# Eight late units of p2 go into the mix's slots of an eight-core kernel, the mix hands over single PSUM banks, SyncE issues x1's stores and GpSimd gates all of p2

**Profiler page.** The page is one execution under the profiler, slowest core; times in us unless marked ns, Lnnn a source line. Parts: engine busy times, 40 slices in busy tenths (PEclk is TensorE's granted clock), DMA queues, the critical chain, the costliest instruction groups (busy, mean ns, idle before and its releaser), DMA issues.

```text
span 461.3 us, 10413 instructions; the slowest of 8 cores (452.2 to 461.3 us)
## 1 busy us (share of the span) xinstructions
PE 398.1 (86%) x3860; PEld 323.4 (70%) x3860; DVE 372.9 (81%) x940; ACT 266.7 (58%) x547; POOL 287.4 (62%) x247
## 2 busy tenths in 40 slices
PE   0687778995999879999999799898899998997993
PEld 0266558542355667778787699897798888997892
DVE  2899997895999753758877889189899997699795
ACT  0145754362556484677777535586577776234795
POOL 0599794240544739979950048057999990793496
PEclk9998699897999897999999999999899999999998
DMA  7999994179485443368677690176554423704975
GB/s 209 326 336 335 329 341 146 55 180 357 154 285 201 161 185 143 128 210 301 220 215 235 178 265 6 49 152 168 183 185 185 185 94 69 207 1 129 234 247 214
DMA packets 51817, 89.97 MB, mean 195 GB/s; under 512 B 35124, under 2 KB 35510, under 8 KB 45112
## 3 DMA queue, kind: packets, MB, share of 16 engines
q1 hardware_dynamic: 44856, 72.54, 50.4%
q10 hardware_dynamic: 6912, 16.78, 10.2%
HBM read 68.34 MB, written 20.97 MB: 194 GB/s over the span
## 4 chain that ended last, share of the span: by engine, by line
PE 53%; DVE 15%; DMA 8%; ACT 5%; issue 5%; POOL 3%; POOLq 0%; ACTq 0%; DVEq 0%
PE ps L641 16%; PE ps L666 12%; DVE arena L978 9%; PE ps L656 8%; PE ps L615 5%; PE ps L625 5%; DMA arena<-x 3%; PE ps L718 3%; POOL arena L588 2%; DMA arena<-z 2%; DMA arena<-x_cols 2%; DMA x_rows<-arena 1%; PE ps L784 1%; DVE arena L1052 1%; ACT arena L814 1%
## 5 line engine op out<-in xcount | busy, mean ns | idle before, releaser
L517 POOL TENSOR_TENSOR arena<-arena 128x512 f32<-128x512 f32 x126 | 156.0, 1257 | 131.2 <-DVE arena L996 67.5
L641 PE MATMUL ps<-arena 64*128 64x128 f32 x1536 | 118.2, 295 | 5.1 <-issue 2.5
L641 PEld LDWEIGHTS ps<-arena 64*128 64x128 f32 x1536 | 102.0, 200 | 12.0 <-issue 9.7
L822 ACT ACTIVATE arena<-ps 128x512 f32<-128x512 f32 x96 | 57.4, 598 | 52.7 <-PE ps L641 32.1
L814 ACT ACTIVATE arena<-ps 128x512 f32<-128x512 f32 x128 | 76.1, 597 | 4.0 <-PE ps L615 2.2
L1029 DVE TENSOR_TENSOR arena<-arena 128x512 f32<-128x512 f32 x73 | 72.4, 1001 | 4.9 <-POOL arena L517 4.8
L1047 DVE TENSOR_TENSOR arena<-ps,arena 128x512 f32<-128x512 f32 x76 | 51.7, 682 | 24.1 <-ACT arena L822 24.0
L718 PE MATMUL ps<-arena 128*128 128x512 f32 x128 | 59.6, 615 | 6.3 <-ACT arena L884 6.3
L978 DVE BATCH_NORM_STATS2 arena<-arena 128x6 f32<-128x128 f32 x256 | 53.6, 280 | 11.8 <-DMA arena<-z 11.7
L520 POOL TENSOR_TENSOR arena<-arena 128x512 f32<-128x512 f32 x55 | 59.2, 1077 | 4.3
L666 PE MATMUL ps<-arena 128*128 128x128 f32 x512 | 58.2, 276 | 2.5 <-DVE arena L1047 1.4
(11 more groups left out here) (126 smaller groups left out, 467.1 us busy)
## 6 DMA issues: line engine op xcount, KB each, us to landing
arena<-z SPq DMA_DIRECT2D x24, 1024.0 KB, 6.6
arena<-x SPq DMA_DIRECT2D x16, 1024.0 KB, 22.4
arena<-x_cols SPq DMA_DIRECT2D x12, 1024.0 KB, 6.0
x_cols<-arena ACTq DMA_DIRECT2D x16, 512.0 KB, 3.5
x_rows<-arena ACTq DMA_DIRECT2D x16, 256.0 KB, 3.9
sg_d<-arena ACTq DMA_DIRECT2D x16, 256.0 KB, 5.0
arena<-x_rows SPq DMA_DIRECT2D x4, 1024.0 KB, 7.2
arena<-x_cols SPq DMA_DIRECT2D x16, 256.0 KB, 6.9
```

Of the source, the lines that this page charges most:

```text
L517: pool.tensor_tensor(x, x, factor_ap(unit, shift_p, shift_3, shift_x), ALU.add).then_inc(shifted, 1)
L641: ins = pe.matmul(o, x, w, start=True, stop=True)
L822: act.activation(dst, src, ACT.Sigmoid).then_inc(sig, 1)
```

**Starting point.**

- median of 3 runs: 460.85 us (459.95 to 461.39)
- the profiled execution's own time: 463.07 us
- its span on the slowest core (core 4): 461.3 us
- spans of the eight cores: 452.2 to 461.3 us
- busy on core 4: PE 398.1 us (86%), DVE 372.9 (81%), POOL 287.4 (62%), ACT 266.7 (58%)
- mean granted TensorE clock of core 4: 0.957

**Reference program.**

```python
def _L1_conv_ref(z1, z2, z3, ...):
    a, b_, c = _ln(z1^T), _ln(z2^T), _ln(z3^T)         # over 64 channels
    z12 = _lin(a, l1) * sigmoid(_lin(a, g1))
    z13 = _lin(a, l2) * sigmoid(_lin(a, g2))
    p2  = _lin(b_, l3) * sigmoid(_lin(b_, g3))
    p3  = _lin(c, l4) * sigmoid(_lin(c, g4))
    t1 = einsum('bikc,bkjc->bijc', p2, z12)
    t2 = einsum('bikc,bjkc->bjic', p3, z13)
    z = sigmoid(_lin(a, g5)) * _lin(_ln(t1 + t2), l5)
    return elu(z)^T

x = x + _L0_conv_ref(_gn(x), fc_w, fc_b)               # the mix: a 16 x 16 matrix on windows of 4 x 4 pixels
x = x + _L1_conv_ref(_gn(x), z2, z3, ...)
```

**Patch.** The mix takes four PSUM banks instead of six, and each bank is handed over by itself (TensorE to VectorE to ScalarE to TensorE) instead of in pairs. In the freed banks 2 and 3 eight of p2's sixteen late units are turned and projected inside mix slots (turned in slots 3, 5, 15, 17, ..., 25, projected in the next one). The other eight come after the mix. All of p2's linear parts are now copied out by ScalarE and gated by GpSimd; VectorE gates none. x1's stores are issued by SyncE instead of ScalarE, with a semaphore for each of the two chunks that lie in the ring, and the loads of z2's chunks stand between them. The statistics of two z2 chunks move to earlier slots. No unit of z12 is turned between p2's units any more; VectorE shifts and scales three of z12's first eight units instead of two. ScalarE's square root for x1's norm comes after all of p2. Filler matmuls (`keep_clock`) are moved.

```diff
--- before.py
+++ after.py
@@ -241,7 +241,8 @@
         const_l, p_l = sem("constants_loaded"), [sem(f"chunk_loaded{s}") for s in range(RING + 1)]
         x_l = [sem(f"x_loaded{s}") for s in range(NXCHUNK)]
         s3_l = [sem(f"z3_stats_loaded{s}") for s in range(2)]
-        st_S, st_A, st_Z, st_B = (sem(f"x1_stored_from_{w}") for w in "SAZB")
+        st_A, st_Z, st_B = (sem(f"x1_stored_from_{w}") for w in "AZB")
+        st_S = [sem(f"x1_stored_from_S{s}") for s in range(len(X_S))]
         g5_st = [sem(f"gate5_stored{s}") for s in range(G5_BUFFERS)]
         up_xl, up_gl = ([sem(f"update_{w}_loaded{q}") for q in range(4)] for w in ("x1", "gate"))
         o_st = sem("out_stored")
@@ -284,9 +285,15 @@
         MIX_WB = [3, 2, 0, 1]
 
         GN_STATS = CHUNKS_SET // 2
-        MIX_STATS = {GN_STATS + 1: 13, GN_STATS + 2: 20, GN_STATS + 3: MIXSLOTS - 5}
-
-        BY_DVE = [UNITS_SET + e for e in (6, 7)]
+        MIX_STATS = {GN_STATS + 1: 12, GN_STATS + 2: 16, GN_STATS + 3: MIXSLOTS - 5}
+
+
+        MIX_TURNS = {m: UNITS_SET // 2 + n for n, m in enumerate((3, 5, *range(15, 27, 2)))}
+        MIX_PROJECTS = {m + 1: unit for m, unit in MIX_TURNS.items()}
+        AFTER_MIX = UNITS_SET // 2 + len(MIX_TURNS)
+        STORES_BEFORE = {GN_STATS + 1: 2, GN_STATS + 2: 3, GN_STATS + 3: 9}
+
+        BY_DVE = [UNITS_SET + e for e in (5, 6, 7)]
         DVE_SCALES = [UNITS_SET + e for e in range(12, UNITS_SET, 3)]
         DVE_LEAD = 3
 
@@ -297,8 +304,6 @@
         ROOT_3_AFTER, TURN_AFTER = 6, (8, 9)
 
 
-        LIN_UNITS = UNITS_SET // 2 + 4
-
         last_p2 = CHUNKS_SET - 1
         s_order = [0, 1, 2, 3, *(("x", k) for k in X_S), *range(4, last_p2), *range(CHUNKS_SET, 2 * CHUNKS_SET),
                    *(("z3", k) for k in range(Z3_IN_B, CHUNKS_SET)), *range(2 * CHUNKS_SET, 4 * CHUNKS_SET)]
@@ -334,6 +339,8 @@
 
         def slot_banks(g):
 
+            if g in MIX_PROJECTS.values() or g == AFTER_MIX:
+                return 2 * BANK, g
             if g < SLOT0[Z12]:
                 return (2 + 2 * (g % 2)) * BANK, g - 1
             first = max(s for s in SLOT0.values() if s <= g)
@@ -423,7 +430,7 @@
                     elif isinstance(before, tuple) and before[0] == "z3":
                         sp.wait_ge(s3_bn, before[1] + 1)
                     elif isinstance(before, tuple):
-                        sp.wait_ge(st_S, 32 * len(X_S))
+                        sp.wait_ge(st_S[X_S.index(before[1])], 32)
                     elif before is not None:
                         sp.wait_ge(turned, CHUNK_UNITS * (before + 1))
                     if isinstance(what, tuple):
@@ -465,8 +472,23 @@
                     load_x(k)
                 for k in X_S:
                     load(("x", k))
-                for n in range(4, CHUNKS_SET):
-                    load(n)
+                load(GN_STATS)
+
+                def store_x1(n):
+
+                    k = MIX_ORDER[n]
+                    wb, h0 = k // PER_WB, k % PER_WB * MIX_H
+                    stored = st_S[X_S.index(k)] if k in X_S else st_A if k in X_A else st_Z if k in X_Z else st_B
+                    sp.wait_ge(x1_r, 4 * (n + 1))
+                    sp.dma_start(x1_cols[:, (wb * ROWWIN + h0) * C:][:, 0:CHUNK // 2], xr[k][:, 0:CHUNK // 2]).then_inc(stored, 16)
+                    sp.dma_start(x1_rows[:, (wb * OWN_H + h0 // 2) * C:][:, 0:CHUNK // 4],
+                                 xr[k][:, CHUNK // 2:][:, 0:CHUNK // 4]).then_inc(stored, 16)
+
+                for n in range(NXCHUNK):
+                    for chunk in STORES_BEFORE:
+                        if n == STORES_BEFORE[chunk]:
+                            load(chunk)
+                    store_x1(n)
 
                 sp.wait_ge(st_A, 32 * len(X_A))
                 sp.wait_ge(st_Z, 32 * len(X_Z))
@@ -537,10 +559,16 @@
                         normalize(u + half // 2 - 2)
                     gate_copied(u)
 
-                for unit in range(half, UNITS_SET):
+                for unit in range(half, half + CHUNK_UNITS):
                     normalize(unit)
                 pool.wait_ge(st_A, 32 * len(X_A))
-                for u in range(half, LIN_UNITS):
+                gate_copied(half)
+                gate_copied(half + 1)
+                for unit in range(half + CHUNK_UNITS, UNITS_SET):
+                    normalize(unit)
+                    if half + CHUNK_UNITS + 1 <= unit < half + CHUNK_UNITS + 7:
+                        gate_copied(unit - CHUNK_UNITS + 1)
+                for u in range(AFTER_MIX, UNITS_SET):
                     gate_copied(u)
                 for unit in range(UNITS_SET, 4 * UNITS_SET):
                     if unit not in BY_DVE:
@@ -631,7 +659,7 @@
                     at, free = slot_banks(g)
                     pe.wait_ge(evac, unit + 1)
 
-                    wait(pe, lin_r if unit - 2 < LIN_UNITS else gated, free)
+                    wait(pe, lin_r if s == P2 else gated, free)
                     for t in range(UNIT):
                         for h in range(2):
                             half_rows = slice(h * C, (h + 1) * C)
@@ -708,35 +736,38 @@
                 for m in range(MIXSLOTS):
                     k, part = MIX_ORDER[m // 2], m % 2
                     pe.wait_ge(mixw_r, MIX_WB.index(k // PER_WB) + 1)
-                    if m == 2:
+                    if m == 1:
 
                         pe.wait_ge(bias_r, 1)
-                    wait(pe, x1_r, m - 2)
                     for b in range(2):
-                        at = (2 + 2 * (m % 3) + b) * BANK
+                        wait(pe, x1_r, 2 * (m - 2) + b + 1)
+                        at = (4 + 2 * (m % 2) + b) * BANK
                         x = xr[k][:, (2 * b + part) * BANK:(2 * b + part + 1) * BANK]
-                        ins = pe.matmul(ps[:, at:at + BANK], mix_w[k // PER_WB + WB // 2 * b], x, start=True, stop=True)
-                    ins.then_inc(mixed, 1)
-                    if MIXSLOTS - 10 <= m < MIXSLOTS - 2:
-                        keep_clock(2, 0)
+                        pe.matmul(ps[:, at:at + BANK], mix_w[k // PER_WB + WB // 2 * b], x, start=True, stop=True).then_inc(mixed, 1)
+                    if m in MIX_TURNS:
+                        turn(MIX_TURNS[m])
+                    if m in MIX_PROJECTS:
+                        project(MIX_PROJECTS[m])
                     if m >= MIXSLOTS - 2:
-                        turn(half + m - MIXSLOTS + 2)
-                pe.wait_ge(x1_r, MIXSLOTS - 2)
-                keep_clock(5, 7)
-
-                for u in range(half, UNITS_SET):
-                    turn(u + 2)
-                    if u < half + 2:
-
-                        pe.wait_ge(x1_r, MIXSLOTS - 1 + u - half)
+                        turn(AFTER_MIX + m - MIXSLOTS + 2)
+
+                for u in range(AFTER_MIX, UNITS_SET):
+                    if u == AFTER_MIX + 1:
+
+                        pe.wait_ge(x1_r, 2 * MIXSLOTS)
                     project(u)
-                    if u == half:
+                    if u + 2 < UNITS_SET:
+                        turn(u + 2)
+                    if u == AFTER_MIX + 2:
                         group_mean(gq[:, 0:WB], 3 * WB, 4)
-                    if u == half + 2:
+                    if u == AFTER_MIX + 5:
                         group_mean(gq[:, 0:WB], 4 * WB, 5)
-
-                for e in range(2, 8):
+                keep_clock(20, 7)
+
+                for e in range(8):
                     turn(UNITS_SET + e)
+                    if e < 5:
+                        keep_clock(3, 7)
                 for wb in range(WB // 2):
                     for e in range(8):
                         g = SLOT0[Z12] + wb * COLS // 2 + 2 * e
@@ -875,40 +906,42 @@
                 act.wait_ge(bias_r, 1)
                 for m in range(MIXSLOTS):
                     k, part = MIX_ORDER[m // 2], m % 2
-                    wb, h0 = k // PER_WB, k % PER_WB * MIX_H
+                    wb = k // PER_WB
                     to_cols, to_rows = xr[k][:, 0:CHUNK // 2], xr[k][:, CHUNK // 2:][:, 0:CHUNK // 4]
-                    act.wait_ge(m_bn, m + 1)
-                    at = (2 + 2 * (m % 3)) * BANK
+                    at = (4 + 2 * (m % 2)) * BANK
                     bias = [gq[:, 3 * WB + w:3 * WB + w + 1] for w in (wb, wb + WB // 2)]
-                    act.activation(to_cols[:, part * BANK:(part + 1) * BANK], ps[:, at:at + BANK], ACT.Identity, bias=bias[0])
+                    act.wait_ge(m_bn, 2 * m + 1)
+                    act.activation(to_cols[:, part * BANK:(part + 1) * BANK], ps[:, at:at + BANK], ACT.Identity, bias=bias[0]
+                                   ).then_inc(x1_r, 1)
+                    act.wait_ge(m_bn, 2 * m + 2)
                     act.activation(view(to_rows, part * BANK // 2, [[C, SLOT_H // 2], [1, C]]),
                                    view(ps, at + BANK, [[TILE, SLOT_H // 2], [1, C]]), ACT.Identity, bias=bias[1]
                                    ).then_inc(x1_r, 1)
```

(59 more changed lines are left out.)

**Predicted.** VectorE and, in slots 15 to 26, TensorE set the mix's pace; TensorE bounds z12. Winning 9 us behind the mix minus 6 lost in it nets 3 us, lasting to the end: 457.6 us, range 451.5 to 463.

**Effect.** Slower: a run takes 1.2% more time than it did.

The changed kernel takes 466.61 us (median of 4 runs, 466.04 to 467.56) against 460.5 us of the kernel before in the same comparison: a ratio of 1.012, 95% interval 1.007 to 1.017. By this ratio it is slower by about 5.5 us; the medians differ by 6.1.

A forecast was written before the change was run, and what follows sets the result against it.

The forecast's parts named there:

- 6 us lost in the mix: Mix: late units at 1.68 us each make TensorE set the pace in slots 15 to 26; ends about 6 us later.
- 9 us won behind it: From the mix's end to z12's first projection: 35 us instead of 43.9, with eight units there, 9 less.
- The step that failed first: Mix: 76 us summed by stretches, ending near 159.5, against an old mix running from 83.5 to 153.7 us.
- 6 to 8 us: Mix: stall of all engines on one z2 load, with the lower clock behind it; starting 4 us earlier removes most.
- The second step: Behind the mix: norm at about 21 us, GpSimd's five units 11, last turns and copies 3, together 35 us.
- the 21 of the prediction: Behind the mix: eight units, copies and norm work 16 us, table load, root and reciprocals 5; x1's norm at about 21.
- GpSimd's part with the turns behind it: Before z12's first projection: GpSimd's five units at 2 x 1.06 take 11 us, the last turns and copies 3.
- The tail risk named: Mix: two-slot buffer makes engines wait, 1 us in each of 12 slots, z2 still stalling: 467 us; slower 0.19.

**Why the prediction was wrong: the place that the units left was cheap, and the place that they went to was not.**

The forecast was 457.6 us, 3 us faster, by a sum of two terms: 6 us lost in the mix, 9 us won behind it. Measured on the mean of the cores it was 10.7 lost and 5.0 won, so both terms had the right sign and the wrong size, and the kernel is 1.2% slower (1.007 to 1.017).

**The main cause.** The eight units cost the mix far more than they were worth behind it. With them left out of the changed kernel's mix, on TensorE, ScalarE and in GpSimd's gate, the mix fell from 77.7 to 63.9 us and the kernel from 1.012 to 0.979 of the time before (0.975 to 0.984). Of these 13.8 us 2.9 are switches of ScalarE's table that the units bring, and 10.9 the units themselves: 1.36 us for each, of the 1.68 that a unit takes TensorE. They cost most of their time because TensorE had little to spare: its own 64 products took 58.4 us of the 64.8 us mix on one core before. VectorE's waits for TensorE in the mix rose on that core from 1.8 to 13.0 us. Behind the mix as many units were worth 5.0 us: z12 began 43.7 us after the mix's end with sixteen there (before) and 38.7 with eight. So 13.8 us were paid to win 5.0. Of the 13.8 us 3.1 came back inside the mix, which without any unit in it took 63.9 us in the changed arrangement and 67.0 in the old one, where VectorE waited 1.8 us for a z2 load on the mean of the cores; that leaves the 10.7 us.

Why so little was won behind the mix is in the traces. Before, TensorE's work on p2 ended last there, at 192.2 us on core 4 where z12 began at 197.6. With half of it gone, x1's norm and GpSimd's first five units of z12, which wait for the norm, end last. With no unit of p2 behind the mix at all, but filler matmuls in TensorE's way, z12 still began 33.9 us after the mix's end; without the fillers' delay it would be about 31, an estimate.

**The step that failed first: what the mix was compared with.** The prediction put the new mix at 76 us, from TensorE's 1.75 us a slot, 1.68 us a unit and VectorE's 2.34 us a slot with statistics. It was 77.7. But the old mix was taken as 70.2 us from core 4, where a z2 load stalled everyone (VectorE for 4.8 us) and the clock fell behind it. The other seven cores took 64.8 to 67.6 us, and VectorE waited there for that load 0 to 2.3 us. The prediction had this load start earlier and return "6 to 8 us"; these came to 5.5 us (70.3 against the 64.8 of the core without the wait) on one core of eight and to 2.2 us on the mean. The wait did go, on all cores, but the loss in the mix was 10.7 us and not 6: 3.2 by the old mix and 1.7 by the new one. Core 4 did win: 461.3 us before, 460.4 after, in the profiled executions. The rest became as slow as it, and the slowest core now is another, at 465.3.

**The second step: the stretch behind the mix.** Forecast were 35 us from the mix's end to z12's first projection; it took 38.7. The norm stood at 21.5 us, close to the 21 of the prediction. What was mis-sized was GpSimd's part with the turns behind it, 14 us forecast and 17.2 measured: its five units took 13.2 us instead of 11, the last turns and copies 3.9 instead of 3. Its operations were priced at 1.06 us, a row in which VectorE did nothing beside it that reads two operands. On core 4 of the changed kernel, GpSimd at z12's start:

```profile
180.00 1.56 POOL L539 TENSOR_TENSOR arena<-arena 128x512 f32<-128x512 f32 x1 [3.66 <-DVE arena L1210]
181.64 1.39 POOL L542 TENSOR_TENSOR arena<-arena 128x512 f32<-128x512 f32 x1
182.99 1.50 POOL L539 TENSOR_TENSOR arena<-arena 128x512 f32<-128x512 f32 x1
184.57 1.39 POOL L542 TENSOR_TENSOR arena<-arena 128x512 f32<-128x512 f32 x1
...
188.84 1.05 POOL L539 TENSOR_TENSOR arena<-arena 128x512 f32<-128x512 f32 x1
189.98 1.06 POOL L542 TENSOR_TENSOR arena<-arena 128x512 f32<-128x512 f32 x1
```

While VectorE shifts and scales its three units, two GpSimd operations take 1.5 and 1.39 us; when VectorE is done, 1.05 and 1.06. VectorE's own first addition, begun ahead of GpSimd's, took 0.69 us, the next two 1.54. The kernel before has it in its own trace, where VectorE worked its two units of z12 (core 4):

```profile
190.16 1.57 POOL L517 TENSOR_TENSOR arena<-arena 128x512 f32<-128x512 f32 x1
191.80 1.39 POOL L520 TENSOR_TENSOR arena<-arena 128x512 f32<-128x512 f32 x1
```

By the Trainium skill (SBUF — State Buffer, "SBUF: two separate sides") GpSimd and VectorE share one pair of ports, held for a whole instruction, when VectorE's operation has two SBUF inputs. That both engines' operations lengthen agrees with a shared pair; that one of them holds it for a whole instruction isn't shown by these rows. The run without p2 behind the mix agrees too: VectorE's norm steps met no gates of GpSimd there and took 0.69 and 0.86 us, and 1.66 and 1.80 in the changed kernel beside the gates:

```profile
166.62 0.69 DVE L1180 TENSOR_TENSOR arena<-arena 128x512 f32<-128x512 f32 x1
167.34 0.86 DVE L1181 SCALAR_TENSOR_TENSOR arena<-arena 128x512 f32<-128x512 f32 x1
```

**ScalarE's table loads** were not in the sum. The changed mix has five where the old one had one, since p2's sigmoids now stand between the layernorms' square roots. With the roots of three chunks computed without a table of their own the mix was 2.9 us shorter (74.8 us). By the Trainium skill (ScalarE: Activation LUTs, "What ACT_TABLE_LOAD costs") a load takes about 1283 ns, the same for every set, and a drain of about 1380 ns comes on top. The trace agrees with 1283 ns for each load, and differs on the drain: in the changed kernel's mix on core 6 a load began 0.02 us behind ScalarE's operation before it, and the next one 0.01 us behind the load.

**What held.** The tail risk named, that the handover with only two slots of buffer would make the engines wait for one another in each filled slot, did not come true: with the handover alone the mix took 65.6 us. A time near the 467 us given for it came by another way. That the earlier load would end the wait for z2, that the new mix would take about 76 us and that the norm would stand at about 21 held as well. (The sum of the terms from 460.85 us gives 457.9, not 457.6; this changes nothing.)

**What stays open.** What the table switches cost the whole kernel isn't shown: without them it took 1.005 of the time before (1.003 to 1.008), an interval that meets the changed kernel's 1.007 to 1.017. What the stretch behind the mix takes with neither units nor fillers is an estimate, as no run had it so. After z12's first projection the changed kernel takes 1.1 us longer than before (264.6 against 263.5); GpSimd has a smaller lead there, but no run isolated that.

**What to carry to other kernels.**

Before work is moved from one stage to another, price it in both places: by the busy time of the engine where it goes, and in the place it leaves by what the stage would take without it. Here TensorE looked busy behind the mix, yet a chain of VectorE, ScalarE and GpSimd of 31 us by our estimate stood behind it, and a unit removed there gave 0.6 us while it cost 1.7 in the mix, its table switches with it. And on several cores take a stage's length from all of them: the slowest core's stall may be its own.

**What the runs showed of the hardware.**

- A transpose of 128 x 128 and a single small product (two matmuls of 64 x 128 in the trace) standing alone between 128 x 512 products took TensorE 0.27 and 0.49 us, 0.87 us of its time together with the gaps; a full unit of four transposes and eight products took 1.72. Fewer instructions saved far less than their share.
- With the units so thinned the granted clock in the mix was 0.955 on the mean of the cores, where it was 1.000 with full units. On one core it stood at half from 122.0 us, behind 1.86 us in which TensorE was idle, and four mix matmuls took 3.55 us there and 1.9 at full clock.
- A GpSimd operation of 128 x 512 took 1.39 to 1.57 us beside VectorE's operations with two operands from SBUF, and 1.05 without; VectorE's took 1.54 to 1.80 beside GpSimd's, and 0.69 to 0.86 without.
- A table load took ScalarE 1.28 us, with 0.02 us before it and 0.01 us behind it.
